# Expert weights fetched per sorted tile into four buffers, without the turning step

### What is the reference?

```python
def _moe(x, ln_w, ln_b, router_w, expert_wv, expert_proj):
    h = _layernorm(x, ln_w, ln_b)
    logits = h @ router_w
    expert_idx = jnp.argmax(logits, axis=-1)
    E = router_w.shape[-1]
    out = jnp.zeros_like(x)
    for e in range(E):
        gv = h @ expert_wv[e]                      # 128 -> 2 * 512
        gate_raw, value = jnp.split(gv, 2, axis=-1)
        y = gate_raw * jax.nn.sigmoid(gate_raw) * value @ expert_proj[e]   # 512 -> 128
        out = out + jnp.where((expert_idx == e)[..., None], y, 0.0)
    return out
```

### What does the change do?

The weights of the four experts are no longer kept in SBUF. One array in DRAM holds, per expert, 128 rows of 1536 numbers (gate, value and down weights side by side; the host lays them out). For each of the seven sorted tiles of a block, the sync engine reads the expert's number and fetches that expert's 128x1536 array into one of four buffers: tiles 0 to 3 after the sorted tokens are loaded, tiles 4 to 6 after the loads of the row shifts, each when the down product that used its buffer is done. The gate and value products are four 128x128 products each, with the weights as the stationary side, so that their results have the 512 inner channels on the partitions, as the down product needs them. The step `turn` falls away on TensorE and ScalarE, and with it two waits. The order tables of TensorE, VectorE and ScalarE are new over their whole length; the table of GpSimd has the same steps in the same order as before. The diff shows a part of TensorE's table and leaves out the rest of the tables.

```diff
 QBLOCK = 16
+SLOTS = 4
+WROW = 2 * DFF + CHUNKS * C
...
-    gate_psum=SORTED, value_psum=SORTED, silu_done=SORTED, gate_read=SORTED, moe_y=SORTED, yT_psum=SORTED,
-    yT_ready=SORTED, down_psum=SORTED, y_ready=SORTED, y_stored=16, gather_turn=1, y_gathered=16 * NT,
+    gate_psum=SORTED, value_psum=SORTED, silu_done=SORTED, gate_read=SORTED, moe_y=SORTED,
+    slot0_loaded=32, slot1_loaded=32, slot2_loaded=32, slot3_loaded=16, down_psum=SORTED, y_ready=SORTED, y_stored=16, gather_turn=1, y_gathered=16 * NT,
...
-PREP_LOADS = 30
+PREP_LOADS = 28
...
-        43), ("sort",), ("shift_rows",), ("ao",), ("exps", 0), ("exps", 1), ("gate", 0), ("exps", 2), ("exps",
-        3), ("value", 0), ("exps", 4), ("transpose_xq",), ("gate", 1), ("exps", 5), ("exps", 6), ("value", 1),
-        ("transpose1",), ("exps", 7), ("exps", 8), ("turn", 0), ("gate1", 0), ("attend", 0, 0), ("attend", 0,
-        1), ("exps", 9), ("down", 0), ("exps", 10), ("gate", 2), ("value", 2), ("turn", 1), ("attend", 0, 2),
-        ("attend", 0, 3), ("exps", 11), ("exps", 12), ("up1", 0), ("down", 1), ("project", 0), ("exps", 13),
-        ("exps", 14), ("gate", 3), ("exps", 15), ("exps", 16), ("value", 3), ("exps", 17), ("turn", 2),
-        ("gate1", 1), ("exps", 18), ("exps", 19), ("attend", 1, 0), ("attend", 1, 1), ("exps", 20), ("down",
-        2), ("exps", 21), ("gate", 4), ("value", 4), ("attend", 1, 2), ("attend", 1, 3), ("exps", 22),
...
+        ("z", 7), ("project1",), ("shift_rows",), ("sort",), ("ao",), ("transpose_xq",), ("exps", 0), ("exps",
+        1), ("gate", 0), ("exps", 2), ("exps", 3), ("value", 0), ("gate1", 0), ("exps", 4), ("exps", 5),
+        ("gate", 1), ("exps", 6), ("transpose1",), ("exps", 7), ("value", 1), ("exps", 8), ("down", 0),
+        ("attend", 0, 0), ("attend", 0, 1), ("up1", 0), ("exps", 9), ("gate", 2), ("exps", 10), ("value", 2),
+        ("exps", 11), ("attend", 0, 2), ("attend", 0, 3), ("gate1", 1), ("down", 1), ("gate", 3), ("exps",
+        12), ("exps", 13), ("up1", 1), ("value", 3), ("project", 0), ("exps", 14), ("exps", 15), ("down", 2),
+        ("exps", 16), ("exps", 17), ("gate", 4), ("exps", 18), ("exps", 19), ("attend", 1, 0), ("attend", 1,
+        1), ("transpose_hq", 0), ("exps", 20), ("exps", 21), ("value", 4), ("exps", 22), ("gate1", 2),
...
-        wgv = sb("wgv", [C, EXPERTS, 2 * DFF])
-        wdn = sb("wdn", [P, EXPERTS, CHUNKS, C])
+        wexp = sb("wexp", [P, SLOTS, WROW])
...
-        ym = view(share_a, [P, 2, DFF], SORTED * P)
-        ymT = view(share_a, [P, 2, CHUNKS, P], SORTED * P + 2 * DFF)
+        ymT = view(share_a, [P, 2, CHUNKS, P], SORTED * P)
...
-                (wgv[:, :, :], w["L0_ffn_expert_wv"].rearrange("e c f -> c e f")),
-                (wdn[:, :, :, :], w["L0_ffn_expert_proj"].rearrange("e (k p) c -> p e k c", p=P)),
...
+                def load_experts(a, b):
+                    for j in range(a, b):
+                        if j >= SLOTS:
+                            sp.wait_ge(down_psum, count(i, DENSE["down_psum"], j - SLOTS + 1))
+                        elif prv is not None:
+                            sp.wait_ge(down_psum, count(prv, DENSE["down_psum"], SORTED))
+                        if j == 0:
+                            sp.wait_ge(placed, count(i, AHEAD["placed"], 1))
+                        chosen = sp.value_load(expert_i[0:1, j:j + 1], min_val=0, max_val=EXPERTS - 1)
+                        sp.dma_start(wexp[:, j % SLOTS, :], experts[bass.ds(chosen, 1), :, :].rearrange(
+                            "a p f -> p (a f)")).then_inc(slot_loaded[j % SLOTS], 16)
...
                     load_sorted()
+                    load_experts(0, SLOTS)
                 if nn is not None:
                     load_x()
                 if nxt is not None:
                     shift_rows()
+                if i is not None:
+                    load_experts(SLOTS, SORTED)
                 if nn is not None:
...
-                def turn(j):
-                    act.wait_ge(yT_psum, count(i, DENSE["yT_psum"], j + 1))
-                    if j >= 2:
-                        act.wait_ge(down_psum, count(i, DENSE["down_psum"], j - 1))
-                    copy(ymT[:, j % 2, :, :].rearrange("p c t -> p (c t)"), ps[:, GATE_BANK[j % 2], :])\
-                       .then_inc(yT_ready, 1)
-
...
-                        dve.wait_ge(yT_psum, count(i, DENSE["yT_psum"], j - 1))
+                        dve.wait_ge(down_psum, count(i, DENSE["down_psum"], j - 1))
                     dve.wait_ge(value_psum, count(i, DENSE["value_psum"], j + 1))
                     dve.wait_ge(gate_read, count(i, DENSE["gate_read"], j + 1))
-                    v.scalar_tensor_tensor(out=ym[:, j % 2, :], in0=sg[:, j % 2, :], scalar=0.5,
+                    v.scalar_tensor_tensor(out=ymT[:, j % 2, :, :].rearrange("p c t -> p (c t)"), in0=sg[:, j % 2, :], scalar=0.5,
                                            in1=ps[:, VALUE_BANK[j % 2], :], op0=ALU.mult, op1=ALU.mult)\
                        .then_inc(moe_y, 1)
...
-                expert = {}
-
...
-                    for j in range(SORTED):
-                        expert[j] = pe.value_load(expert_i[0:1, j:j + 1], min_val=0, max_val=EXPERTS - 1)
 
                 def gate(j):
                     if j == 1:
                         pe.wait_ge(ao_added, count(i, DENSE["ao_added"], 1))
                     elif j:
-                        pe.wait_ge(yT_ready, count(i, DENSE["yT_ready"], j - 1))
+                        pe.wait_ge(gate_read, count(i, DENSE["gate_read"], j - 1))
                     pe.wait_ge(hsT_ready, count(i, DENSE["hsT_ready"], j // NT + 1))
-                    mm(ps[:, GATE_BANK[j % 2], :], hsT[:, tile(j)],
-                       wgv[:, bass.ds(expert[j], 1), 0:DFF].rearrange("c a f -> c (a f)"),
-                       start=True, stop=True).then_inc(gate_psum, 1)
+                    pe.wait_ge(slot_loaded[j % SLOTS], count(i, DENSE[f"slot{j % SLOTS}_loaded"], 16 * (j // SLOTS + 1)))
+                    for c in range(CHUNKS):
+                        ins = mm(ps[:, GATE_BANK[j % 2], tile(c)], wexp[:, j % SLOTS, tile(c)], hsT[:, tile(j)],
+                                 start=True, stop=True)
+                    ins.then_inc(gate_psum, 1)
 
                 def value(j):
+                    pe.wait_ge(slot_loaded[j % SLOTS], count(i, DENSE[f"slot{j % SLOTS}_loaded"], 16 * (j // SLOTS + 1)))
                     if j < 2:
                         pe.wait_ge(hsT_ready, count(i, DENSE["hsT_ready"], 2))
                     else:
                         pe.wait_ge(y_ready, count(i, DENSE["y_ready"], j - 1))
-                    mm(ps[:, VALUE_BANK[j % 2], :], hsT[:, tile(j)],
-                       wgv[:, bass.ds(expert[j], 1), DFF:2 * DFF].rearrange("c a f -> c (a f)"),
-                       start=True, stop=True).then_inc(value_psum, 1)
-
-                def turn(j):
+                    for c in range(CHUNKS):
+                        ins = mm(ps[:, VALUE_BANK[j % 2], tile(c)], wexp[:, j % SLOTS, tile(CHUNKS + c)],
+                                 hsT[:, tile(j)], start=True, stop=True)
+                    ins.then_inc(value_psum, 1)
+
+                def down(j):
                     pe.wait_ge(moe_y, count(i, DENSE["moe_y"], j + 1))
                     for c in range(CHUNKS):
-                        ins = tr(ps[:, GATE_BANK[j % 2], tile(c)], ym[:, j % 2, tile(c)], idn)
-                    ins.then_inc(yT_psum, 1)
-
-                def down(j):
-                    pe.wait_ge(yT_ready, count(i, DENSE["yT_ready"], j + 1))
-                    for c in range(CHUNKS):
                         ins = mm(ps[:, VALUE_BANK[j % 2], 0:C], ymT[:, j % 2, c, :],
-                                 wdn[:, bass.ds(expert[j], 1), c, :].rearrange("p a c -> p (a c)"),
-                                 start=(c == 0), stop=(c == CHUNKS - 1))
+                                 wexp[:, j % SLOTS, tile(2 * CHUNKS + c)], start=(c == 0), stop=(c == CHUNKS - 1))
                     ins.then_inc(down_psum, 1)
 
...
+    expert_in = _np.asarray(inputs["L0_ffn_expert_wv"])
+    expert_out = _np.asarray(inputs["L0_ffn_expert_proj"]).reshape(EXPERTS, CHUNKS, P, C).transpose(0, 2, 1, 3)
+    arrays["in_experts"] = _np.ascontiguousarray(
+        _np.concatenate([expert_in, expert_out.reshape(EXPERTS, P, CHUNKS * C)], axis=2))
+    experts = nc.dram_tensor("in_experts", (EXPERTS, P, WROW), F32, kind="ExternalInput").ap()
```

More of the change, by code:

```diff
@@ L142 @@
     pe=[
[L143 to L162, removed]
@@ L163 @@
-        40), ("z", 6), ("mix1", 1), ("row_max", 41), ("row_max", 42), ("z", 7), ("project1",), ("row_max",
-        43), ("sort",), ("shift_rows",), ("ao",), ("exps", 0), ("exps", 1), ("gate", 0), ("exps", 2), ("exps",
-        3), ("value", 0), ("exps", 4), ("transpose_xq",), ("gate", 1), ("exps", 5), ("exps", 6), ("value", 1),
-        ("transpose1",), ("exps", 7), ("exps", 8), ("turn", 0), ("gate1", 0), ("attend", 0, 0), ("attend", 0,
```

(110 more changed lines are left out.)

### What did one profiled run look like?

How to read it: one execution, slowest core, us unless ns; L and a number is a source line. 1 busy time by engine, 2 the same in 40 slices (tenths; PEclk the granted TensorE clock), 3 DMA queues, 4 the chain that set the end, 5 groups by cost and what they waited for, 6 DMA issues and landing times.

```text
span 3378.3 us, 51928 instructions
## 1 busy us (share of the span) xinstructions
PE 2893.4 (86%) x17423; PEld 1612.7 (48%) x17423; DVE 2296.7 (68%) x7719; ACT 1738.4 (51%) x4252; POOL 870.8 (26%) x1140
## 2 busy tenths in 40 slices
PE   1589899898989899898989989898988989899854
PEld 1145455454645455463545545454554545454432
DVE  5565777767677777768777676776767677755442
ACT  1255555565555556555555555554555555455521
POOL 0010222323231232323122232312223232222323
PEclk7699899899989989999999999898999999899965
DMA  4130303020020303012030301103030110300000
GB/s 108 23 47 8 49 2 59 2 40 20 15 45 2 58 2 47 13 21 39 2 58 2 47 13 26 34 5 55 2 47 13 26 33 7 50 2 21 1 12 3
DMA packets 112907, 89.32 MB, mean 26 GB/s; under 512 B 11202, under 2 KB 107268, under 8 KB 112644
## 3 DMA queue, kind: packets, MB, share of 16 engines
q1 hardware_dynamic: 93956, 70.25, 13.1%
q0 software_dynamic: 4096, 8.40, 1.1%
q10 hardware_dynamic: 14592, 7.34, 0.8%
HBM read 27.05 MB, written 16.19 MB: 13 GB/s over the span
## 4 chain that ended last, share of the span: by engine, by line
PE 56%; DVE 13%; issue 8%; POOL 8%; DMA 7%; ACT 4%; SPq 4%; POOLq 0%; DVEq 0%; ACTq 0%
PE ps L1589 6%; PE ps L1824 5%; PE ps L1604 5%; PE ps L1659 4%; DMA yg<-y_sorted,place_i 4%; PE ps L1566 4%; DVE ps L1028 4%; PE ps L1723 4%; PE ps L1744 4%; POOL share_s L738 4%; PE ps L1705 3%; PE ps L1626 3%; PE ps L1635 3%; SPq L670 3%; PE ps L1648 3%
## 5 line engine op out<-in xcount | busy, mean ns | idle before, releaser
L1028 DVE CUSTOM_DVE_ANT_0 ps<-ps,causal_b 128x384 f32<-128x384 f32 (+3 forms) x2048 | 949.9, 519 | 256.7 <-PE ps L1705 172.3
L876 ACT ACTIVATE share_a<-ps,nma 128x128 f32<-128x128 f32 (+3 forms) x1024 | 531.9, 527 | 246.9 <-DVE nma L1028 242.3
L944 ACT ACTIVATE share_z<-ps 128x512 f32<-128x512 f32 (+1 forms) x704 | 370.7, 563 | 404.5 <-PE ps L1725 371.3
L721 POOL TENSOR_TENSOR vn<-va,rla 128x512 f32<-128x512 f32 x128 | 133.5, 1043 | 1010.9 <-DVE rla L1183 933.1
L1705 PE MATMUL ps<-kst,qst 96*128 96x128 bf16 (+3 forms) x1024 | 252.0, 329 | 86.0 <-DMA kst<-part 44.1
L1566 PE MATMUL ps<-xnTd,wkqT 128*128 128x512 f32 x512 | 284.3, 683 | 29.7 <-ACT share_a L876 29.7
L1589 PE MATMUL ps<-kq_odd 64*128 64x128 f32 (+3 forms) x1024 | 221.7, 515 | 100.5 <-ACT share_a L876 89.0
L1604 PE MATMUL ps<-share_a,vn 128*64 128x512 f32 (+3 forms) x2048 | 304.5, 439 | 0.4 <-POOL vn L721 0.4
L797 POOL TENSOR_TENSOR share_s<-share_s 128x352 f32<-128x352 f32 (+1 forms) x80 | 80.8, 1010 | 851.4 <-DVE share_s L1088 851.4
L1723 PE MATMUL ps<-qst,kst 99*128 99x512 bf16 (+3 forms) x1024 | 255.3, 304 | 13.0 <-ACT share_z L944 8.9
L1604 PEld LDWEIGHTS ps<-share_a,vn 128*64 128x64 f32 x2048 | 135.8, 137 | 199.4 <-issue 170.6
(11 more groups left out here) (248 smaller groups left out, 5640.6 us busy)
## 6 DMA issues: line engine op xcount, KB each, us to landing
qst<-part SPq DMA_DIRECT2D x144, 128.0 KB
kst<-part SPq DMA_DIRECT2D x144, 128.0 KB
share_r<-h_sorted SPq DMA_DIRECT2D x16, 448.0 KB, 3.5
y_sorted<-share_a ACTq DMA_DIRECT2D x16, 448.0 KB, 3.0
xin<-in_L_attn_x SPq DMA_DIRECT2D x16, 256.0 KB, 3.9
xk<-xn SPq DMA_DIRECT2D x16, 256.0 KB, 15.5
xres<-in_L_attn_x SPq DMA_DIRECT2D x16, 256.0 KB, 13.0
out<-xn SPq DMA_DIRECT2D x16, 256.0 KB, 16.1
```

The lines of the kernel that those rows point to most:

```text
L876: activation(pa[:, h % 4, OFF[t]:OFF[t] + P * (t + 1)], ps[:, b + k, 0:P * (t + 1)], ACT.Exp, bias=nma[:, h, t:t + 1], scale=-1.0, accum_o ...
L944: activation(pt[:, n % 2, h % 4:h % 4 + k, 0:wd], src, ACT.Exp, scale=SCALE_B)\
L1028: return v.tensor_tensor_reduce(out=at, in0=at, in1=causal_b[:, T - P * (t + 1):T], scale=-1.0, scalar=3e38, op0=ALU.add, op1=ALU.min, acc ...
```

### What were the times without the change?

| | |
|---|---|
| median of 3 runs | 3374.2 us (3372.18 to 3394.67) |
| profiled execution | 3380.11 us, span 3378.3 us |
| TensorE matmuls busy | 2893.4 us, 86% of the span |
| VectorE busy | 2296.7 us, 68% |
| ScalarE busy | 1738.4 us, 51% |
| GpSimd busy | 870.8 us, 26% |
| granted TensorE clock, mean | 0.916 |
| DMA moved | 89.32 MB, mean 26 GB/s |

### Faster or slower?

Faster: a run takes 4.5% less time than it did.

The changed kernel takes 3224.5 us (median of 4 runs, 3222.6 to 3232.8) against 3376.3 us (4 runs) before: the ratio is 0.9545, with a 95% interval of 0.9506 to 0.9584.

What follows compares the result with a forecast made beforehand. TensorE was taken to bound the expert stretch (busy 83.41 of 89 us). A net 5.4 us per block, 86 in 16, plus some 6 at the start made 92 us, 80% kept: 3300 us, between 3262 and 3355.

Steps and rivals of the forecast that it cites:

- The register reads: Expert stretch: moving seven register loads off TensorE removes its idle time without a releaser, 2.78 us per block.
- The turning step on TensorE's path: Expert stretch: four transposes per sorted tile hold the chain 0.45 us; removing them saves 3.15 us per block.
- The order tables: Stretch before the sort: new tables can win or lose some us per block; 80% of the 92 us kept.
- No wait on the fetches: Last three fetches per block: 9.4 us each, 14.7 us available, no wait; slower kernel (3508 us if late), chance 0.07.
- The start: Kernel start: TensorE waits 28.4 us for first loads; 3.1 MB fewer should give back some 6 us.
- the narrow products: Expert stretch: gate and value as four narrow products each, 0.95 against 0.91 us; 14 cost about 0.56 us more.

### Why was the prediction wrong: right direction, half the size?

The kernel went from 3376.3 to 3224.5 us, 152 us less, where 74 us were forecast (3300 us, between 3262 and 3355). The time fell mainly by three things: TensorE no longer reads seven expert numbers in a row (81 us when the reads are put back), it no longer does the transposes (47.5 us), and its steps and those of VectorE and ScalarE have a new order (42 us). The forecast failed at two of its terms. The register reads were priced by their idle time alone, at 44 us, and the lower granted clock of TensorE behind that pause was left out. The new order tables were booked as a loss of 18 us, and gained 42.

- **The turning step on TensorE's path: right.** The forecast took 50 us for the transposes, by their 0.45 us per tile in the chain. With the transposes alone put back the changed kernel took 3272.1 us, 47.5 us more. The gate and value products, each now four narrow ones, cost 8.1 us of busy time more, where 9 us were forecast.
- **The register reads: right cause, wrong size.** The forecast took 2.78 us per block, 44 us, the idle time that the trace showed while TensorE read the seven expert numbers. With the seven reads put back in a row, unused, the changed kernel took 3305.7 us, 81 us more. The other part is what stands behind the pause: the output product of the dense attention, whose work is the same, takes 9.01 us after the reads and 7.31 us without, because the granted clock in its first 3.4 us is 0.56 in place of 1.00. Over the run, pauses (49.7 us) and slower product (30.5 us) make 80 us. Spread over the tiles, the same reads cost only 18 us and the product stays at 7.31 us; in the kernel before, spreading them saved 47.5 us (3331.5 us against 3379.0). In the kernel before itself the pauses sum to 44.1 us and the product is 26.2 us longer than in the changed kernel (143.2 against 117.0), an estimate of 70 us for this term. The evidence lay in the trace of before: its output product ran 64 records of 128x128 in 9.01 us, 0.141 us each, beside down products of the same shape at 0.95 us for eight, 0.119 each.
- **The order tables: wrong.** The forecast took a fifth off for them, some 18 us. With the old tables in the changed kernel it took 3266.6 us, so the new ones give 42 us. In the old order TensorE has one pause of 5.19 us per block, in which it waits for exponentials of ScalarE, and then runs at a granted clock of 0.50 for at least 3.3 us. In the new order the longest such pause is about 2 us in most blocks; the waits of the score products on those exponentials fall from 99.8 to 50.0 us in total, and the mean granted clock rises from 0.924 to 0.932. TensorE's idle time falls by 22 us and its busy time by 14 us, 36 us between the two profiled executions. Which of the three changed tables does this was not tried.
- **No wait on the fetches: right.** With 108 of 112 fetches of weights left out the changed kernel took 3232.5 us, the same within its spread. The forecast had 9.4 us for a fetch and 14.7 us between a free buffer and its next use. A fetch of 768 KB lands in 5.4 us, and the three of a block that wait for a buffer land 8 to 10 us ahead of their use in the median, and at least 1.4 us, in the last block.
- **The start: right in size.** With 3.1 MB of weights less to load first, 6 us were forecast, an estimate whose allowance for overlap no row gave (3.1 MB at the forecast's 84 GB/s are 37 us). TensorE's first wait fell from 28.4 to 20.3 us, and its first key and query product starts 5.9 us earlier. The loads alone were not tried.

The Trainium skill, in its page "TensorE: Matmul & The Clock Gate", under "What's actually happening", says that "the default state is throttled, and activity releases the throttle". The traces agree: 0.50 is granted in the last 3.1 us of the pause of 5.19 us and in the 3.3 us behind it, and 1.00 in the output product that follows no pause.

The terms undone one by one make 81 + 47.5 + 42 + 8, less 8 for the narrow products: 171 us, 19 more than the 152 measured. Some 10 of the 19 us are the reads, which make 80 us of pauses and slower product when put back, but made 70 in the kernel before; the other 9 were not taken apart. With 70 us for the reads, their term was 26 us too small, and that of the tables 60 us (42 gained in place of 18 lost): 86 us, against 78 us that were missing.

### What carries over to other kernels?

When a pause of TensorE is to be removed, price the work behind it too: compare its duration with the same shape elsewhere in the trace, and read the granted clock there. Register reads on an engine that computes are better placed one by one between products, or moved to the queue that issues the transfers; seven in a row cost 81 us here, spread 18. Weights fetched per tile cost nothing that could be measured here, where a fetch landed in 5.4 us and a buffer was free 12 to 15 us ahead of its next use in 15 of the 16 blocks and 7 to 8 us in the last.
